# Two layer normalizations written as one subtract-and-multiply on GpSimd, in a gated two-layer transformer kernel

## The chip, the cores and the metric

The kernel runs on one core of one Trainium2 chip. A core has five engines that run their own instruction queues in order and meet only through semaphores: TensorE (PE: matrix multiplications and transposes into PSUM banks), VectorE (DVE), ScalarE (ACT), GpSimd (POOL) and SyncE (SP, which issues DMAs). The metric is the device time of one execution in microseconds, as the median of several runs; beside it stands one execution taken by the hardware profiler.

## What is computed

Input x has 8 sequences of 128 tokens with 128 features, and a context of the same shape. Four residual updates follow one another, each of them on a layer normalization of x without weights:

```python
x = x + tanh(g_xattn[0]) * L0_xattn(layernorm(x), ctx, ctx)   # 16 heads, causal
x = x + tanh(g_ffn[0])   * L0_ffn(layernorm(x))               # quantized gate/up/down
x = x + tanh(g_xattn[1]) * L1_xattn(layernorm(x), ctx, ctx)   # one head, causal, no weights
x = x + tanh(g_ffn[1])   * L1_ffn(layernorm(x))               # top-1 router, 8 experts, plus a residual MLP
```

with `layernorm(x) = (x - mean) / sqrt(var + 1e-5)` over the features. The last part normalizes once more with weights, chooses one of 8 experts for each token (each expert takes 128 tokens), runs the experts and adds a dense MLP.

## The kernel before

Tokens are in 8 blocks b = 0 to 7, one sequence each, with the 128 tokens of a block on the partitions and the features as columns: `x[:, b, :]` is a tile of 128x128 float32. The four parts are pipelined over the blocks: while one block is in the last part, later ones are still in the first. Nothing is scheduled at run time. For each engine a table of words (`PE_ORDER`, `ACT_ORDER`, `DVE_ORDER`, `POOL_ORDER`, `SP_ORDER`) lists the steps in the order in which the engine executes them, a step and a block in each word (`rstd_a:3`), and each step waits for the semaphores of what it needs. An engine that waits holds up all that is behind it in its table.

The names that matter here, with k = 0 for the feed-forward part (f), 1 for the second attention (a) and 2 for the router (e):

- Statistics: VectorE's `stats_f/a/e` and `aggr_f/a/e` (L711, L717) put mean and variance of a block into `mv[:, k, b, :]`.
- GpSimd's `rstd_f/a/e` (L351 to L355) adds the epsilon into `ve` and raises to the power -0.5 into `rs`; each instruction waits for the one before it. The router has a second addition (L353) and a second column in `rs`, since it is normalized twice.
- GpSimd's `shift_a` and `shift_e` (L366) compute `nmr = -mean * rstd`, one column.
- ScalarE's `norm_a` (L489) writes `ax[:, b % 2, :]`, and `norm_z` (L496) writes `z_tok[:, b, 0:P]`, as an activation with `rs` as scale and `nmr` as bias.
- TensorE transposes them: `turn_ax` (L1082) for the attention scores, `turn_z` (L1107) for the router's logits (L1112). ScalarE copies the transposes out of PSUM (L541, and `copy_at`, L563).
- Also on GpSimd: `mask0` to `mask3` (L340) zero the upper triangle of the first attention's probabilities, for which TensorE's `values` (L1008) waits; `scl_f` (L373, L375) makes the scale of the gate's tanh (`tanh_g`, ScalarE, L519); `scl_d` (L380); and `scatter` (L389), an indirect DMA of a block's `z_tok` rows into the experts' slots in DRAM, for which the indices come from `choose` and `place` on VectorE.
- VectorE's `step_f` (L735 to L738) needs `rstd_f`; `max_a` (L776), the row maxima of the second attention, stands behind it in VectorE's table.

After the last `turn_z`, the logits, the hidden layer of the residual MLP and the placement of blocks 4 to 7 follow, then scatters 4 to 7, the experts, and the output.

Of the kernel before, what the change touches and what calls it, by code (L numbers as in the profile page):

```python
# [10 lines left out]
ALU = mybir.AluOpType  # L11
ACT = mybir.ActivationFunctionType
AX = mybir.AxisListType

P = 128
NB = 8
# [25 lines left out]
def gated_flamingo(nc, a):  # L42
    ctx = ExitStack()
    with ctx:
        def sb(name, shape, dt=F32):
            return ctx.enter_context(nc.sbuf_tensor(name, shape, dt))

        def sem(name):
            return ctx.enter_context(nc.semaphore(name))

        def dram(name, shape, dt):
# [7 lines left out]
        x = sb("x", [P, NB, P])  # L59
# [54 lines left out]
        st = sb("st", [P, 3, NB, 6])  # L114
        mv = sb("mv", [P, 3, NB, 2])
        rs = sb("rs", [P, 3, NB, 2])
        nmr = sb("nmr", [P, 3, NB])
        ve = sb("ve", [P, 3, NB, 2])
        res = sb("res", [P, 2, NB])
        fx = sb("fx", [P, 2, P])  # L120
# [7 lines left out]
        ax = sb("ax", [P, 2, P])  # L128
# [4 lines left out]
        z_tok = sb("z_tok", [P, NB, P + 1])  # L133
# [36 lines left out]
            st_ready exp_done masked pv_done o_copied ot_ready c_norm ct_ready ct_copied wo_ready x1_done  # L170
            f_var f_rstd f_inv f_scl round_ready fqt_ready fqt_copied gate_ready up_ready
            tanh_g gate_read up_read ft_ready d_scl ftr_ready ftt_ready ftt_copied down_ready x2_done
            a_var a_rstd ax_ready axt_ready axt_copied as_ready asc_ready p_done pt_ready
            pt_copied av_ready x3_done
            e_var e_rstd z_ready zt_ready at_ready lg_ready lg_copied x4_done
            lg_max g_exp onehot_ready loc_ready loc_read idx_ready coef_ready
            r1_ready rh_ready put_out disp_in0 disp_in1 tok_ready dt_ready dt_copied
            h_ready h_done y_ready y_done moe_out moe_in0 moe_in1 r2_ready x5_done x6_done
# [1 line left out]
        s = {n: sem(n) for n in names}  # L180
# [88 lines left out]
        def _(g):  # L269
            steps = [0]  # L270

            def then(ins):
                steps[0] += 1
                ins.then_inc(s["pool_step"], 1)
                g.wait_ge(s["pool_step"], steps[0])
# [3 lines left out]
            def mark(key, ins):  # L279
                steps[0] += 1  # L280
                written[key] = steps[0]
                ins.then_inc(s["pool_step"], 1)

            def needs(key):
                g.wait_ge(s["pool_step"], written[key])
# [60 lines left out]
            def rstd(k, var_sem):  # L346
                def step(b):
                    m, v_ = mv[:, k, b], ve[:, k, b]
                    n = 2 if k == 2 else 1
                    g.wait_ge(s[var_sem], b + 1)  # L350
                    then(g.tensor_scalar(v_[:, 0:1], m[:, 1:2], EPS, None, ALU.add))  # L351
                    if k == 2:
                        then(g.tensor_scalar(v_[:, 1:2], v_[:, 0:1], EPS_IN, m[:, 1:2], ALU.mult,  # L353
                                             ALU.add))
                    ins = g.tensor_tensor(rs[:, k, b, 0:n], v_[:, 0:n], half_neg[:, 0:n], ALU.pow)  # L355
                    if k == 0:
                        ins.then_inc(s["f_rstd"], 1)
                    else:
                        mark((k, "rstd", b), ins)
                return step  # L360

            def shift(k, out_sem):
                def step(b):
                    n = 1 if k == 2 else 0
                    needs((k, "rstd", b))
                    g.tensor_scalar(nmr[:, k, b:b + 1], mv[:, k, b, 0:1], rs[:, k, b, n:n + 1],  # L366
                                    -1.0, ALU.mult, ALU.mult).then_inc(s[out_sem], 1)
                return step

            def scl_f(b):  # L370
                g.wait_ge(s["f_inv"], b + 1)
# [11 lines left out]
            def scatter(b):  # L383
                g.wait_ge(s["idx_ready"], GROUP_OF[b] + 1)
                if b == 0:
# [10 lines left out]
                        
                        "rstd_f": rstd(0, "f_var"),
                        "scl_f": scl_f, "scl_d": scl_d,
                        "rstd_a": rstd(1, "a_var"), "shift_a": shift(1, "a_rstd"),
                        "rstd_e": rstd(2, "e_var"), "shift_e": shift(2, "e_rstd"),  # L400
                        "scatter": scatter}
            steps_of.update({f"mask{u}": mask_unit(u) for u in range(NU)})
            for name, b in POOL_ORDER:
# [3 lines left out]
            for e in range(E):  # L407
                g.wait_ge(s["y_done"], e + 1)
                g.indirect_dma_start(  # L409
                    out=moe_dram, out_offset=bass.IndirectOffsetOnAxis(ap=tok_i[:, e:e + 1], axis=0),  # L410
# [5 lines left out]
        def _(act):  # L416
# [41 lines left out]
            def exp_unit(u):  # L458
                def step(b):
                    n = NU * b + u  # L460
                    act.wait_ge(s["st_ready"], n + 1)
                    if n >= NPR:
                        act.wait_ge(s["pv_done"], n - NPR + 1)
                    act.activation(pr[:, n % NPR, :, :],  # L464
                                   unit_bank("scores_t", u, b)[:, :].rearrange(
                                       "p (j q) -> p j q", j=HU),
                                   ACT.Exp, scale=float(DK) ** -0.5).then_inc(s["exp_done"], 1)
                return step
# [12 lines left out]
                act.copy(c_t[:, b % 2, :], bank[BANK["turn_c", b]][:, 0:P]).then_inc(  # L481
                    s["ct_copied"], 1)

            def norm(k, out, rstd_sem, used_sem, out_sem):
                def step(b):
                    act.wait_ge(s[rstd_sem], b + 1)
                    if b >= 2:
                        act.wait_ge(s[used_sem], b - 1)
                    act.activation(out[:, b % 2, :], x[:, b, :], ACT.Identity,  # L489
                                   bias=nmr[:, k, b:b + 1],  # L490
                                   scale=rs[:, k, b, 0:1]).then_inc(s[out_sem], 1)
                return step

            def norm_z(b):
                act.wait_ge(s["e_rstd"], b + 1)
                act.activation(z_tok[:, b, 0:P], x[:, b, :], ACT.Identity, bias=nmr[:, 2, b:b + 1],  # L496
                               scale=rs[:, 2, b, 1:2]).then_inc(s["z_ready"], 1)


            def round_f(b):  # L500
                act.wait_ge(s["f_inv"], b + 1)
# [64 lines left out]
            def copy_lg(b):  # L566
# [5 lines left out]
                        "copy_nm": copy_nm, "copy_o": copy_o, "copy_ct": copy_ct,  # L572
                        "round_f": round_f, "copy_fq": copy_fq, "tanh_g": tanh_g,
                        "round_ft": round_ft, "copy_ft": copy_ft,
                        "norm_a": norm(1, ax, "a_rstd", "axt_ready", "ax_ready"),
                        "copy_ax": copy_ax, "exp_a": exp_a, "copy_pt": copy_pt,
                        "norm_z": norm_z, "copy_at": copy_at, "copy_lg": copy_lg}
            steps_of.update({f"exp{u}": exp_unit(u) for u in range(NU)})
            for name, b in ACT_ORDER:
                steps_of[name](b)  # L580

            for n in range(2 * NC):
                half, k = n // NC, n % NC
# [604 lines left out]
def order(text):  # L1188

    return [(name, int(b)) for name, b in (word.split("@")[0].split(":") for word in text.split())]  # L1190


def banks(text):
# [52 lines left out]
    copy_nm:4 tanh_g:0 exp3:3 round_f:1 copy_o:3 copy_q:6 exp0:4 round_ft:0 copy_fq:1 copy_v:3  # L1246
    exp1:4 tanh_g:1 exp2:4 copy_ct:3 copy_k:7 copy_x:7 copy_nm:5 exp3:4 round_f:2 round_ft:1
    copy_o:4 copy_q:7 exp0:5 copy_ft:0 copy_fq:2 exp1:5 tanh_g:2 exp2:5 copy_ft:1 copy_ct:4
    round_f:3 copy_nm:6 exp3:5 norm_a:0 round_ft:2 copy_o:5 copy_fq:3 copy_ax:0 copy_ft:2
    round_f:4 exp0:6 copy_ct:5 tanh_g:3 exp1:6 exp2:6 copy_nm:7 copy_fq:4 exp3:6 tanh_g:4  # L1250
    exp_a:0 round_ft:3 copy_o:6 copy_pt:0 exp0:7 exp1:7 exp2:7 copy_ft:3 round_f:5 round_ft:4
    exp3:7 copy_ct:6 copy_fq:5 copy_ft:4 tanh_g:5 copy_o:7 norm_a:1 norm_a:2 copy_ax:1 norm_a:3
    copy_ax:2 norm_z:0 copy_ct:7 exp_a:1 copy_ax:3 exp_a:2 copy_pt:1 round_ft:5 exp_a:3
    copy_at:0 copy_ft:5 copy_lg:0 round_f:6 copy_pt:2 round_f:7 copy_fq:6 copy_pt:3 copy_fq:7
    tanh_g:6 norm_z:1 norm_a:4 copy_at:1 copy_ax:4 copy_lg:1 norm_z:2 norm_a:5 tanh_g:7
    round_ft:6 exp_a:4 copy_at:2 copy_ft:6 copy_lg:2 copy_ax:5 round_ft:7 copy_pt:4 norm_z:3
    exp_a:5 copy_ft:7 copy_at:3 copy_pt:5 norm_a:6 copy_lg:3 norm_z:4 copy_ax:6 copy_at:4
    norm_a:7 exp_a:6 copy_lg:4 copy_ax:7 copy_pt:6 norm_z:5 exp_a:7 copy_at:5 copy_pt:7
    copy_lg:5 norm_z:6 copy_at:6 norm_z:7 copy_lg:6 copy_at:7 copy_lg:7""")
DVE_ORDER = order("""  # L1260
    stats0:0 aggr0:0 stats0:1 aggr0:1 norm0:0 stats0:2 aggr0:2 stats0:3 norm0:1 aggr0:3 stats0:4
    norm0:2 aggr0:4 stats0:5 aggr0:5 stats0:6 aggr0:6 stats0:7 aggr0:7 norm0:3 norm0:4 norm0:5
# [24 lines left out]
    add_bo:7 mask0:0 mask1:0 mask2:0 make_zeros:0 make_routing:0 mask3:0 mask0:1 mask1:1 mask2:1  # L1287
    mask3:1 mask0:2 mask1:2 mask2:2 rstd_f:0 mask3:2 scl_f:0 mask0:3 mask1:3 mask2:3 rstd_f:1
    scl_f:1 mask3:3 scl_d:0 mask0:4 rstd_f:2 mask1:4 mask2:4 scl_f:2 mask3:4 scl_d:1 rstd_f:3
    scl_f:3 mask0:5 mask1:5 rstd_a:0 shift_a:0 mask2:5 mask3:5 scl_d:2 rstd_f:4 scl_f:4 mask0:6  # L1290
    mask1:6 mask2:6 mask3:6 rstd_a:1 shift_a:1 scl_d:3 rstd_f:5 mask0:7 mask1:7 mask2:7 scl_f:5
    rstd_a:2 shift_a:2 mask3:7 rstd_e:0 rstd_a:3 shift_a:3 rstd_f:6 shift_e:0 scl_d:4 scl_f:6
    scl_d:5 rstd_f:7 rstd_e:1 rstd_a:4 shift_a:4 shift_e:1 rstd_e:2 rstd_a:5 shift_e:2 shift_a:5
    scl_f:7 scl_d:6 rstd_e:3 shift_e:3 scl_d:7 rstd_a:6 shift_a:6 rstd_e:4 shift_e:4 rstd_a:7
    shift_a:7 rstd_e:5 shift_e:5 scatter:0 scatter:1 rstd_e:6 shift_e:6 rstd_e:7 shift_e:7
    scatter:2 scatter:3 scatter:4 scatter:5 scatter:6 scatter:7""")


# [43 lines left out]
```

## Time and profile before

| | |
|---|---|
| median of 3 runs | 164.79 us (164.42 to 164.83) |
| profiled execution | 164.3 us, of which the span of the profile is 162.6 us |
| busy: PE, DVE, ACT, POOL | 134.2, 105.1, 93.4, 88.2 us |
| granted TensorE clock, mean | 0.923 |

The busy time is the sum over an engine's instructions and says nothing of who waits for whom. For that the profile has three views: the chain of work that ended last, followed back from the last instruction to what released it; the table of waits; and the instructions in order of time, each with the idle time ahead of it and what ended it.

### The profile page before, as it was taken

How to read it: one execution, taken by the hardware profiler on the slowest of the kernel's cores; microseconds unless marked ns; L12 is line 12 of the kernel's file. 1: busy time of each engine (PE TensorE's matmuls, PEld its weight loads, DVE VectorE, ACT ScalarE, POOL GpSimd, SP SyncE). 2: the span in 40 equal slices, each digit the busy share in tenths (PEclk: the TensorE clock that was granted, in tenths of full speed). 3: DMA queues.
4: the chain of work that ended last, by engine and by line, in shares of the span. 5: the costliest groups of instructions: out<-in, count | busy, mean ns of one | idle time of the engine just before them, and what ended most of it. 6: DMA issues, size and time to landing. Idle time of an engine off the chain costs nothing.

```text
span 162.6 us, 4195 instructions
## 1 busy us (share of the span) xinstructions
PE 134.2 (83%) x1438; PEld 100.8 (62%) x1438; DVE 105.1 (65%) x359; ACT 93.4 (57%) x234; POOL 88.2 (54%) x200
## 2 busy tenths in 40 slices
PE   0799999999999899899886865968289729999990
PEld 0796977676858567474554534845144218998990
DVE  2455992995669798989996896684148416223344
ACT  0172439527483867868896977956354863666000
POOL 2489969608173664737887587377754500355400
PEclk9999999999999999999999997585557995999998
DMA  5950130401900048002920000000000040000143
GB/s 119 297 213 4 10 125 4 133 26 16 359 27 0 0 143 371 14 0 60 387 83 0 0 0 2 0 6 16 16 29 14 21 130 0 20 23 26 32 129 131
DMA packets 6117, 12.15 MB, mean 75 GB/s; under 512 B 876, under 2 KB 4360, under 8 KB 5840
## 3 DMA queue, kind: packets, MB, share of 16 engines
q1 hardware_dynamic: 5008, 10.33, 18.8%
q0 software_dynamic: 512, 0.76, 1.5%
q10 hardware_dynamic: 576, 0.79, 1.3%
q8 instruction: 12, 0.20, 0.5%
q14 instruction: 9, 0.07, 0.1%
HBM read 9.47 MB, written 2.63 MB: 74 GB/s over the span
## 4 chain that ended last, share of the span: by engine, by line
PE 48%; POOL 18%; DVE 10%; issue 9%; DMA 9%; ACT 3%; POOLq 0%; ACTq 0%; DVEq 0%; SPq 0%
POOL rs L355 6%; PE bank L930 6%; PE bank L1170 5%; PE bank L974 5%; PE bank L993 5%; PE bank L947 4%; PE bank L970 4%; PE bank L1181 4%; PE bank L1008 4%; POOL disp_dram L389 3%; DMA wk<-wk_in 2%; POOL ve L351 2%; POOL pr L340 2%; PE bank L1064 2%; DMA disp<-disp_dram 2%
## 5 line engine op out<-in xcount | busy, mean ns | idle before, releaser
L340 POOL TENSOR_SCALAR_AFFINE_SELECT pr<-pr 128x512 f32<-128x512 f32 x32 | 20.2, 647 | 14.2 <-ACT pr L464 14.1
L679 DVE TENSOR_REDUCE nmax<-bank 128x4 f32<-128x512 f32 x32 | 20.1, 683 | 2.8 <-PE bank L974 2.6
L464 ACT ACTIVATE pr<-bank 128x512 f32<-128x512 f32 x32 | 18.1, 597 | 6.6 <-PE bank L993 6.5
L409 POOL DMA_INDIRECT moe_dram<-zeros,tok_i x8 | 7.8, 970 | 16.7 <-DVE zeros L885 15.5
L355 POOL TENSOR_TENSOR rs<-ve,half_neg 128x1 f32<-128x1 f32 (+1 forms) x24 | 14.9, 622 | 2.0
L930 PE MATMUL bank<-ctx_t,wk 128*128 128x128 f32 x64 | 11.1, 335 | 5.2 <-DMA wk<-wk_in 5.2
L1008 PE MATMUL bank<-pr,v_st 128*32 128x128 f32 x256 | 12.8, 283 | 1.5 <-POOL pr L340 1.4
L596 ACT ACTIVATE h_t<-bank,cols 128x128 f32<-128x128 f32 x32 | 9.1, 368 | 8.1 <-PE bank L1170 8.1
L930 PEld LDWEIGHTS bank<-ctx_t,wk 128*128 128x128 f32 x64 | 10.2, 244 | 5.3 <-DMA wk<-wk_in 5.2
L389 POOL DMA_INDIRECT disp_dram<-z_tok,put_i x8 | 8.2, 1021 | 6.3 <-DVE put_i L823 3.6
L974 PEld LDWEIGHTS bank<-k,q 9*128 9x128 f32 x256 | 7.9, 186 | 3.4 <-issue 3.4
L1170 PE MATMUL bank<-xn_t,iw 128*128 128x128 f32 x64 | 9.7, 306 | 0.0
L993 PE MATMUL bank<-q,k 9*128 9x128 f32 x256 | 9.3, 281 | 0.4 <-DVE nmax L679 0.4
L1008 PEld LDWEIGHTS bank<-pr,v_st 128*32 128x32 f32 x256 | 5.4, 108 | 6.6 <-issue 2.5
L974 PE MATMUL bank<-k,q 9*128 9x128 f32 x256 | 9.4, 283 | 0.0
L1170 PEld LDWEIGHTS bank<-xn_t,iw 128*128 128x128 f32 x64 | 9.1, 221 | 0.4 <-issue 0.4
L1132 PE MATMUL bank<-a_t,w_res 128*128 128x512 f32 x16 | 9.1, 718 | 0.0
L351 POOL TENSOR_SCALAR ve<-mv 128x1 f32<-128x1 f32 x24 | 5.7, 238 | 6.2 <-DVE mv L717 4.9
L1181 PE MATMUL bank<-ow,h_t 128*128 128x128 f32 x64 | 8.7, 278 | 0.3 <-ACT h_t L596 0.3
L947 PE MATMUL bank<-xn_t,wq 128*128 128x128 f32 x64 | 8.9, 285 | 0.0
L885 DVE TENSOR_TENSOR zeros<-bank,rows 128x128 f32<-128x128 f32 x8 | 2.3, 292 | 10.2 <-PE bank L1181 10.2
L993 PEld LDWEIGHTS bank<-q,k 9*128 9x128 f32 x256 | 7.9, 186 | 1.5 <-issue 1.2
(174 smaller groups left out, 349.7 us busy)
## 6 DMA issues: line engine op xcount, KB each, us to landing
iw<-iw_in SPq DMA_DIRECT2D x1, 2048.0 KB, 9.1
ow<-ow_in SPq DMA_DIRECT2D x1, 2048.0 KB, 7.8
w_raw<-w_ffn_in SPq DMA_DIRECT2D x1, 768.0 KB, 7.8
rows<-rows_in SPq DMA_DIRECT2D x1, 576.0 KB, 4.9
disp_dram<-zeros SPq DMA_DIRECT2D x1, 516.0 KB, 4.7
disp<-disp_dram SPq DMA_DIRECT2D x2, 258.0 KB, 2.9
ctx_tok<-ctx_tok_in SPq DMA_DIRECT2D x1, 512.0 KB, 3.5
w_res<-w_res_in SPq DMA_DIRECT2D x1, 512.0 KB, 3.9
```

The costliest lines, as they stand in the source:

```text
L340: g.affine_select(out=pr[:, n % NPR, :, :], in_=pr[:, n % NPR, :, :], compare_op=ALU.is_ge, fill=0.0, base=0, pattern=[[0, HU], [1, P]], c ...
L355: ins = g.tensor_tensor(rs[:, k, b, 0:n], v_[:, 0:n], half_neg[:, 0:n], ALU.pow)
L389: g.indirect_dma_start(out=disp_dram, out_offset=bass.IndirectOffsetOnAxis(ap=put_i[:, b:b + 1], axis=0), in_=z_tok[:, b, :], in_offset=No ...
L464: act.activation(pr[:, n % NPR, :, :], unit_bank("scores_t", u, b)[:, :].rearrange("p (j q) -> p j q", j=HU), ACT.Exp, scale=float(DK) ** ...
L679: v.tensor_reduce(nmax[:, b % 2, HU * u:HU * u + HU], unit_bank("scores", u, b)[:, :].rearrange("p (j k) -> p j k", j=HU), AX.X, ALU.max, ...
L930: last = pe.matmul(o[:, P * j:P * j + P], wk[:, j, :], ctx_t[:, tokens(b)], start=True, stop=True)
L947: last = pe.matmul(o[:, P * j:P * j + P], wq[:, j, :], xn_t[:, tokens(b)], start=True, stop=True)
L974: last = pe.matmul(unit_bank("scores", u, b)[:, P * j:P * j + P], q4[group_rows(u), j, tokens(b)], k4[group_rows(u), j, tokens(b)], start= ...
L993: last = pe.matmul(unit_bank("scores_t", u, b)[:, P * j:P * j + P], k4[group_rows(u), j, tokens(b)], q4[group_rows(u), j, tokens(b)], star ...
L1008: last = pe.matmul(o[SLOT * j:SLOT * j + SLOT, P * u:P * u + P], v_st[:, b, HU * u + j, :], pr[:, n % NPR, j, :], start=True, stop=True)
L1170: last = pe.matmul(bank[e % 2][:, P * k:P * k + P], iw[:, e, P * k:P * k + P], d_t[:, e, :], start=True, stop=True)
L1181: last = pe.matmul(bank[4 + e % 2][:, 0:P], h_t[:, e % 2, k, :], ow[:, e, k, :], start=(k == 0), stop=(k == NC - 1))
```

## The change

`shift_a` and `shift_e` on GpSimd and `norm_a` and `norm_z` on ScalarE are removed. In their place GpSimd has `norm_a` and `norm_z`: one `tensor_scalar` on the 128x128 tile with the mean and the reciprocal deviation as column operands, subtract and then multiply. They stand in GpSimd's table where the shifts stood. `nmr` and the semaphores `a_rstd` and `e_rstd` are gone. The wait that keeps `ax` from being overwritten before it is transposed moves with `norm_a` from ScalarE to GpSimd. The tables of the other three engines are the same.

```diff
-            def shift(k, out_sem):
-                def step(b):
-                    n = 1 if k == 2 else 0
-                    needs((k, "rstd", b))
-                    g.tensor_scalar(nmr[:, k, b:b + 1], mv[:, k, b, 0:1], rs[:, k, b, n:n + 1],
-                                    -1.0, ALU.mult, ALU.mult).then_inc(s[out_sem], 1)
-                return step
+            def norm_a(b):
+                needs((1, "rstd", b))
+                if b >= 2:
+                    g.wait_ge(s["axt_ready"], b - 1)
+                g.tensor_scalar(ax[:, b % 2, :], x[:, b, :], mv[:, 1, b, 0:1], rs[:, 1, b, 0:1],
+                                ALU.subtract, ALU.mult).then_inc(s["ax_ready"], 1)
+
+            def norm_z(b):
+                needs((2, "rstd", b))
+                g.tensor_scalar(z_tok[:, b, 0:P], x[:, b, :], mv[:, 2, b, 0:1], rs[:, 2, b, 1:2],
+                                ALU.subtract, ALU.mult).then_inc(s["z_ready"], 1)
...
-            def norm(k, out, rstd_sem, used_sem, out_sem):
-                def step(b):
-                    act.wait_ge(s[rstd_sem], b + 1)
-                    if b >= 2:
-                        act.wait_ge(s[used_sem], b - 1)
-                    act.activation(out[:, b % 2, :], x[:, b, :], ACT.Identity,
-                                   bias=nmr[:, k, b:b + 1],
-                                   scale=rs[:, k, b, 0:1]).then_inc(s[out_sem], 1)
-                return step
-
-            def norm_z(b):
-                act.wait_ge(s["e_rstd"], b + 1)
-                act.activation(z_tok[:, b, 0:P], x[:, b, :], ACT.Identity, bias=nmr[:, 2, b:b + 1],
-                               scale=rs[:, 2, b, 1:2]).then_inc(s["z_ready"], 1)
...
-    rstd_a:2 shift_a:2 mask3:7 rstd_e:0 rstd_a:3 shift_a:3 rstd_f:6 shift_e:0 scl_d:4 scl_f:6
+    rstd_a:2 norm_a:2 mask3:7 rstd_e:0 rstd_a:3 norm_a:3 rstd_f:6 norm_z:0 scl_d:4 scl_f:6
```

GpSimd's queue at blocks 4 and 5 of the second attention and 1 and 2 of the router, ending with `scl_f` for block 7. Before, with the shifts as `nmr`:

```order
L351 TENSOR_SCALAR ve<-mv 128x1
L355 TENSOR_TENSOR rs<-ve,half_neg 128x1
L366 TENSOR_SCALAR nmr<-mv,rs 128x1 x2
L351 TENSOR_SCALAR ve<-mv 128x1
L353 TENSOR_SCALAR ve<-ve,mv 128x1
L355 TENSOR_TENSOR rs<-ve,half_neg 128x2
L351 TENSOR_SCALAR ve<-mv 128x1
L355 TENSOR_TENSOR rs<-ve,half_neg 128x1
L366 TENSOR_SCALAR nmr<-mv,rs 128x1 x2
L373 TENSOR_SCALAR fa<-w_step,fa 128x1
```

The same place in the changed kernel:

```order
L350 TENSOR_SCALAR ve<-mv 128x1
L354 TENSOR_TENSOR rs<-ve,half_neg 128x1
L365 TENSOR_SCALAR ax<-x,mv,rs 128x128
L370 TENSOR_SCALAR z_tok<-x,mv,rs 128x128
L350 TENSOR_SCALAR ve<-mv 128x1
L352 TENSOR_SCALAR ve<-ve,mv 128x1
L354 TENSOR_TENSOR rs<-ve,half_neg 128x2
L350 TENSOR_SCALAR ve<-mv 128x1
L354 TENSOR_TENSOR rs<-ve,half_neg 128x1
L370 TENSOR_SCALAR z_tok<-x,mv,rs 128x128
L365 TENSOR_SCALAR ax<-x,mv,rs 128x128
L376 TENSOR_SCALAR fa<-w_step,fa 128x1
```

Each shift of one column has become an operation on 128 columns, ahead of the same successors.

ScalarE's queue at the same blocks, from the gate's tanh of block 6 (`sg`) to that of block 7. Before:

```order
L519 ACTIVATE sg<-bank,fa 128x512
L496 ACTIVATE z_tok<-x,nmr,rs 128x128
L489 ACTIVATE ax<-x,nmr,rs 128x128
L563 ACTIVATE a_t<-bank,cols 128x128
L541 ACTIVATE ax_t<-bank 128x128
L568 COPY lg<-bank 128x10
L496 ACTIVATE z_tok<-x,nmr,rs 128x128
L489 ACTIVATE ax<-x,nmr,rs 128x128
L519 ACTIVATE sg<-bank,fa 128x512
```

And in the changed kernel:

```order
L507 ACTIVATE sg<-bank,fa 128x512
L551 ACTIVATE a_t<-bank,cols 128x128
L529 ACTIVATE ax_t<-bank 128x128
L556 COPY lg<-bank 128x10
L507 ACTIVATE sg<-bank,fa 128x512
```

The four activations that waited for a shift are gone; the copies and the tanh keep their order.

## Rows read from the trace of the kernel before

**Rows 1.** Chain that ended last, 60 to 124 us: start us, us, what

```profile
66.15 0.27 POOL nmr L366
66.42 0.60 POOL pr L340
...
83.01 0.27 POOL nmr L366
...
86.45 0.27 POOL nmr L366
...
87.79 0.22 DVE fa L735
...
94.68 0.50 POOL nmr L366 x2
...
97.74 0.50 POOL nmr L366 x2
98.24 0.28 POOL fa L373
...
98.84 0.13 ACT sg L519
...
107.09 0.30 POOL nmr L366
...
110.31 0.05 POOL nmr L366
...
115.39 0.27 POOL nmr L366
...
117.55 0.50 ACT z_tok L496
```

**Rows 2.** Waits, 80 to 121 us: who for whom, us in total, times, longest

```profile
ACT z_tok L496 <- POOL nmr L366: 6.5, 7, 2.7
...
PE bank L1107 <- ACT z_tok L496: 6.4, 5, 2.8
```

**Rows 3.** Stretch 100 to 121 us: its length, busy PE, PEld, DVE, ACT, POOL, clock, DMA

```profile
100.00:121.00 21.00, 14.94 (x68) 10.92 (x69) 11.47 (x54) 12.93 (x39) 13.51 (x29) 0.58 0.04 12
```

**Rows 4.** GpSimd's groups by form: count, busy us, mean ns of one, idle before

```profile
L340 POOL TENSOR_SCALAR_AFFINE_SELECT pr<-pr 128x512 f32<-128x512 f32 x32 | 20.2, 647 | 14.2 <-ACT pr L464 14.1
...
L366 POOL TENSOR_SCALAR nmr<-mv,rs 128x1 f32<-128x1 f32 x16 | 4.2, 267 | 1.4
...
L334 POOL TENSOR_TENSOR x<-x,rows 128x128 f32<-128x128 f32 x8 | 3.5, 456 | 0.2 <-DVE xn L637 0.2
L375 POOL TENSOR_SCALAR fa<-fa,w_step 128x1 f32<-128x1 f32 x8 | 2.7, 335 | 0.0
L373 POOL TENSOR_SCALAR fa<-w_step,fa 128x1 f32<-128x1 f32 x8 | 2.4, 303 | 5.2 <-DVE fa L738 5.2
...
L329 POOL TENSOR_SCALAR rows<-rows,tg 128x128 f32<-128x128 f32 x1 | 0.6, 627 | 0.0
...
L288 POOL TENSOR_SCALAR_AFFINE_SELECT ident<-ident 128x128 f32<-128x128 f32 x1 | 0.3, 282 | 0.3 <-POOL ident L287 0.3
```

**Rows 5.** GpSimd in order of time: start, us, instruction, idle before it and releaser

```profile
78.73 0.30 POOL L351 TENSOR_SCALAR ve<-mv 128x1 f32<-128x1 f32 x1 [0.53 <-DVE mv L717]
...
90.04 0.28 POOL L380 TENSOR_SCALAR fa<-fa,w_step 128x1 f32<-128x1 f32 x1 [0.91 <-DVE fa L766]
...
102.20 0.31 POOL L380 TENSOR_SCALAR fa<-fa,w_step 128x1 f32<-128x1 f32 x1 [1.28 <-DVE fa L766]
...
105.58 0.23 POOL L351 TENSOR_SCALAR ve<-mv 128x1 f32<-128x1 f32 x1 [0.75 <-DVE mv L717]
...
117.25 0.26 POOL L366 TENSOR_SCALAR nmr<-mv,rs 128x1 f32<-128x1 f32 x1
...
118.01 1.10 POOL L389 DMA_INDIRECT disp_dram<-z_tok,put_i  x1 [0.49 <-issue]
```

**Rows 6.** TensorE in order of time: the transposes of ax for blocks 1 and 2

```profile
85.54 0.61 PE L1082 MATMUL bank<-ident,ax 128*128 128x128 f32 x2
```

More of the change, by code:

```diff
@@ L116, in gated_flamingo @@
         rs = sb("rs", [P, 3, NB, 2])
-        nmr = sb("nmr", [P, 3, NB])
         ve = sb("ve", [P, 3, NB, 2])
@@ L172, in gated_flamingo @@
             tanh_g gate_read up_read ft_ready d_scl ftr_ready ftt_ready ftt_copied down_ready x2_done
-            a_var a_rstd ax_ready axt_ready axt_copied as_ready asc_ready p_done pt_ready
+            a_var ax_ready axt_ready axt_copied as_ready asc_ready p_done pt_ready
             pt_copied av_ready x3_done
-            e_var e_rstd z_ready zt_ready at_ready lg_ready lg_copied x4_done
+            e_var z_ready zt_ready at_ready lg_ready lg_copied x4_done
             lg_max g_exp onehot_ready loc_ready loc_read idx_ready coef_ready
@@ L398, in _ @@
                         "scl_f": scl_f, "scl_d": scl_d,
-                        "rstd_a": rstd(1, "a_var"), "shift_a": shift(1, "a_rstd"),
-                        "rstd_e": rstd(2, "e_var"), "shift_e": shift(2, "e_rstd"),
+                        "rstd_a": rstd(1, "a_var"), "norm_a": norm_a,
+                        "rstd_e": rstd(2, "e_var"), "norm_z": norm_z,
                         "scatter": scatter}
@@ L574, in _ @@
                         "round_ft": round_ft, "copy_ft": copy_ft,
-                        "norm_a": norm(1, ax, "a_rstd", "axt_ready", "ax_ready"),
                         "copy_ax": copy_ax, "exp_a": exp_a, "copy_pt": copy_pt,
-                        "norm_z": norm_z, "copy_at": copy_at, "copy_lg": copy_lg}
+                        "copy_at": copy_at, "copy_lg": copy_lg}
             steps_of.update({f"exp{u}": exp_unit(u) for u in range(NU)})
@@ L1248 @@
     copy_o:4 copy_q:7 exp0:5 copy_ft:0 copy_fq:2 exp1:5 tanh_g:2 exp2:5 copy_ft:1 copy_ct:4
-    round_f:3 copy_nm:6 exp3:5 norm_a:0 round_ft:2 copy_o:5 copy_fq:3 copy_ax:0 copy_ft:2
+    round_f:3 copy_nm:6 exp3:5 round_ft:2 copy_o:5 copy_fq:3 copy_ax:0 copy_ft:2
     round_f:4 exp0:6 copy_ct:5 tanh_g:3 exp1:6 exp2:6 copy_nm:7 copy_fq:4 exp3:6 tanh_g:4
     exp_a:0 round_ft:3 copy_o:6 copy_pt:0 exp0:7 exp1:7 exp2:7 copy_ft:3 round_f:5 round_ft:4
-    exp3:7 copy_ct:6 copy_fq:5 copy_ft:4 tanh_g:5 copy_o:7 norm_a:1 norm_a:2 copy_ax:1 norm_a:3
-    copy_ax:2 norm_z:0 copy_ct:7 exp_a:1 copy_ax:3 exp_a:2 copy_pt:1 round_ft:5 exp_a:3
+    exp3:7 copy_ct:6 copy_fq:5 copy_ft:4 tanh_g:5 copy_o:7 copy_ax:1
+    copy_ax:2 copy_ct:7 exp_a:1 copy_ax:3 exp_a:2 copy_pt:1 round_ft:5 exp_a:3
     copy_at:0 copy_ft:5 copy_lg:0 round_f:6 copy_pt:2 round_f:7 copy_fq:6 copy_pt:3 copy_fq:7
[L1255 to L1259, printed above, removed]
+    tanh_g:6 copy_at:1 copy_ax:4 copy_lg:1 tanh_g:7
+    round_ft:6 exp_a:4 copy_at:2 copy_ft:6 copy_lg:2 copy_ax:5 round_ft:7 copy_pt:4
+    exp_a:5 copy_ft:7 copy_at:3 copy_pt:5 copy_lg:3 copy_ax:6 copy_at:4
+    exp_a:6 copy_lg:4 copy_ax:7 copy_pt:6 exp_a:7 copy_at:5 copy_pt:7
+    copy_lg:5 copy_at:6 copy_lg:6 copy_at:7 copy_lg:7""")
 DVE_ORDER = order("""
@@ L1289 @@
     scl_f:1 mask3:3 scl_d:0 mask0:4 rstd_f:2 mask1:4 mask2:4 scl_f:2 mask3:4 scl_d:1 rstd_f:3
-    scl_f:3 mask0:5 mask1:5 rstd_a:0 shift_a:0 mask2:5 mask3:5 scl_d:2 rstd_f:4 scl_f:4 mask0:6
-    mask1:6 mask2:6 mask3:6 rstd_a:1 shift_a:1 scl_d:3 rstd_f:5 mask0:7 mask1:7 mask2:7 scl_f:5
-    rstd_a:2 shift_a:2 mask3:7 rstd_e:0 rstd_a:3 shift_a:3 rstd_f:6 shift_e:0 scl_d:4 scl_f:6
-    scl_d:5 rstd_f:7 rstd_e:1 rstd_a:4 shift_a:4 shift_e:1 rstd_e:2 rstd_a:5 shift_e:2 shift_a:5
-    scl_f:7 scl_d:6 rstd_e:3 shift_e:3 scl_d:7 rstd_a:6 shift_a:6 rstd_e:4 shift_e:4 rstd_a:7
-    shift_a:7 rstd_e:5 shift_e:5 scatter:0 scatter:1 rstd_e:6 shift_e:6 rstd_e:7 shift_e:7
+    scl_f:3 mask0:5 mask1:5 rstd_a:0 norm_a:0 mask2:5 mask3:5 scl_d:2 rstd_f:4 scl_f:4 mask0:6
+    mask1:6 mask2:6 mask3:6 rstd_a:1 norm_a:1 scl_d:3 rstd_f:5 mask0:7 mask1:7 mask2:7 scl_f:5
+    rstd_a:2 norm_a:2 mask3:7 rstd_e:0 rstd_a:3 norm_a:3 rstd_f:6 norm_z:0 scl_d:4 scl_f:6
+    scl_d:5 rstd_f:7 rstd_e:1 rstd_a:4 norm_a:4 norm_z:1 rstd_e:2 rstd_a:5 norm_z:2 norm_a:5
+    scl_f:7 scl_d:6 rstd_e:3 norm_z:3 scl_d:7 rstd_a:6 norm_a:6 rstd_e:4 norm_z:4 rstd_a:7
+    norm_a:7 rstd_e:5 norm_z:5 scatter:0 scatter:1 rstd_e:6 norm_z:6 rstd_e:7 norm_z:7
     scatter:2 scatter:3 scatter:4 scatter:5 scatter:6 scatter:7""")
```

## The prediction

> **What bounds the kernel now.** I read the chain of work that ended last first, since the shares of busy time say only that TensorE is busy over most of the span. From 78.7 us to the last normalization at 118 us that chain runs mainly through GpSimd, and the rows that interest us are the small ones called nmr, the shift `-mean*rstd` that the change removes [rows 1]. The reader should see how many of them stand on the chain: those of blocks a0, a2, a3 (a for the second attention, e for the router), then pairs at 94.68 and 97.74, then three between 107 and 111, then 115.39. The table of waits says the same from the other side: ScalarE stood 6.5 us for nmr before the router's normalization, and TensorE 6.4 us for z_tok [rows 2]. In the stretch 100 to 121 us GpSimd is busy 13.51 of 21 us and TensorE has a granted clock of 0.58, so for most of it the lower of its two levels of 1.2 and 2.4 GHz, in a stretch in which it often stands still [rows 3]. So in this stretch the end is set by GpSimd's row of small dependent instructions, and not by ScalarE, which the change relieves.
>
> **The change part by part.** ScalarE loses 16 activations of about 0.5 us (0.50 for the last one, [rows 1]), 8 us of work in all. GpSimd loses 16 shifts of 0.267 us and gains 16 operations of 128x128 elements, whose duration I call D. No such operation (two steps, two column operands, 128 columns) is in the trace. Its nearest row is the `tensor_scalar` on a 128x128 tile with one column operand and one step, 0.627 us [rows 4]. The second step and second column cost 0.335 against 0.303 on one column, 0.03 more. So **D = 0.66 us**. From below: the affine select takes 0.282 us for 128 columns and 0.647 for 512, that is 0.95 ns a column; on top of the 0.335 of the small two-step form this gives 0.335 + 127 x 0.00095 = 0.456, which is also what the addition of two 128x128 tiles takes. From above: the one-step form costs (627-303)/127 = 2.55 ns a column; if the second step costs that again, D = 0.66 + 0.32 = 0.98. It can't be under the 0.267 of the same instruction on one column. I take 0.66 since it rests on the same operation and the same tile.
>
> Where an nmr stands on the chain and something else follows on GpSimd, each costs D - 0.267 = 0.39 us more. I follow them in the order of the program.
> - a0: behind its shift (66.15) stands the mask of the first attention (66.42), for which TensorE waits, and the chain goes on without slack [rows 1]: +0.39.
> - a1: the next dependent GpSimd instruction stood 0.53 us waiting for VectorE [rows 5]; 0.39 fits in it: 0.
> - a2 and a3: the chain runs rs, nmr, mask, rstd of e0, rstd of a3, nmr, rstd of f6, and then VectorE's step_f at 87.79 [rows 1]: +0.78. VectorE works in order, and the row maxima of attentions 1 to 3 stand behind step_f, so all of this arrives: now +1.17.
> - e0: behind it GpSimd waits 0.91 us for VectorE [rows 5]: 0.
> - a4 and e1, then e2 and a5: both pairs are on the chain without idle time between [rows 1]: +1.56. Behind the second pair stands scl_f for block 7 (98.24 to 98.52), for which ScalarE's tanh of the gate waits. Before, ScalarE came to that tanh only at 98.84, 0.28 after it could have (with 0.04 for the signal), because its two normalizations stood ahead of it. That gap is what ScalarE's relief gives back on the path: -0.28. Now +2.45.
> - e3 and a6: idle times of 1.28 and 0.75 us, both ended by VectorE, take them up [rows 5]: 0.
> - e4, a7, e5, e6: from 105.58 to 117.28 GpSimd waits for nobody but its own instructions and the two scatters: +1.56. Now +4.01.
> - e7: before, from the start of nmr (117.25, [rows 5]) to the end of the activation (117.55 + 0.50 = 118.05, [rows 1]) 0.80 us; now one operation of D: 0.66, thus -0.14.
>
> Sum: 11 x 0.39 - 0.28 - 0.14 = **+3.9 us**. As a formula it is 12 x D - 4.0 us, which the other cases use. After e7 nothing changes: the transpose, logits and the placement of the last blocks follow as before, and scatters 2 and 3, which also move, are done before the last indices come (the first starts 4.4 us later than at 118.01 [rows 5], the second ends near 125, and scatter 4 stood at the end of a path that is itself 3.9 us later).
>
> The added wait: norm_a for block b waits on GpSimd until TensorE has transposed block b-2, since ax has two buffers; behind it stand the rstd steps of later blocks. Only a3 is near. It needs the transpose of a1, which TensorE did at 85.54, the first of two within 0.61 us [rows 6]; that stands behind the last mask of the first attention, so it comes 0.78 us later and is over by 86.9 at the latest. The normalization of a3 can start at 86.45 + 0.78 = 87.2. The wait costs 0, with 0.3 us in hand. The ScalarE work removed has no other place where it ended a wait on the chain: its copies and exponentials wait for VectorE or TensorE there, and those are late by GpSimd's lateness.
>
> **The rivals.** (1) *GpSimd streams the tile*, D = 0.456 from the affine select: 12 x 0.456 - 4.0 = +1.5 us, 166.3 us. For it speaks that its masks do so; against it, that the 0.627 row is a tensor_scalar and doesn't. The Trainium skill, page GPSIMD Engine Reference, section 4.1 (Engine selection), says that one-input elementwise work on GpSimd "is roughly line-rate"; with the clock of 1.2 GHz in its section 1 that is an estimated 0.11 us for 128 columns, D = 0.44 and a sum of +1.3 us. The 0.627 us row of this trace disagrees with that rule.
> (2) *The second step costs as much as the first*, D = 0.98: +7.8, and 0.2 more at a1, where the 0.53 us no longer hide it: +8.0 us, 172.8 us. The one-column rows (0.303 to 0.335) speak neither way, since there a column costs nothing.
> (3) *Faster: ScalarE's standing in line was what cost.* At the router's normalization ScalarE waits 6.5 us in order, with copies and exponentials behind. If the new operation costs little more than the shift, each link GpSimd-ScalarE-TensorE becomes GpSimd-TensorE. By the formula this decides at D = 0.33; at the floor of 0.267 it gives -0.8 us, 164.0 us. Against it are all three wide GpSimd rows [rows 4].
> (4) *It moves nothing*: the slack beside the chain is larger than read, or the scatter of the last blocks hides it; 164.8 us. Against it, GpSimd's wait for the last indices before scatter 4 follows the last normalization itself.
>
> **How the numbers follow.** The profiled execution took 164.3 us with a span of 162.6; the sum gives 168.2 for it. It lies 0.5 below the median of 164.79, so the median becomes 164.8 + 3.9 = **168.7 us**. Chances: D near 0.66 (0.55 to 0.80), 0.54; rival 1, 0.17; rival 2, 0.17; rival 3, 0.07; rival 4, 0.05. The range goes from 166.1 (just under rival 1) to 172.8 (rival 2). A change of 0.3% is about what a measurement of this kernel can tell from none. Slower by more than that 0.88, within it 0.05, faster 0.07.
>
> **What would show it.** In the changed kernel's profile the two new GpSimd groups (ax and z_tok, x8 each) have a mean near 660 ns; a mean of 460 or 980 decides for rivals 1 or 2 at once. GpSimd's busy time should rise by 16 x 0.39 = 6 us, ScalarE's fall by 8. The step_f at 87.79 should come near 89.0, the tanh at 98.84 near 101.3, the last z_tok end at about 122 instead of 118.05, and the stretch behind it keep its length. ScalarE's waits for nmr are gone, and TensorE's for z_tok name GpSimd and are longer than 6.4 us. I am wrong if the mean is right and the last z_tok comes much under 121: then an idle time that I read as closed was open. Were it later than 123, the low clock of TensorE would have spread over the longer waits, which I priced at nothing.

## The result and the profile after

The changed kernel takes **169.06 us** (median of 5 runs, 168.88 to 169.83) against 164.83 us (median of 5 runs) for the kernel before beside it: a ratio of 1.0267, 95% interval 1.0244 to 1.0290. It is slower by 4.2 us; 168.7 was forecast, in a range of 166.1 to 172.8. The profiled execution has a span of 168.1 us; it is the longest of the five, the others have 167.1 to 167.4.

The two new groups on GpSimd, in the view of its groups by form (count, busy us, mean ns of one, idle before), which answer to [rows 4]:

```profile
L365 POOL TENSOR_SCALAR ax<-x,mv,rs 128x128 f32<-128x128 f32 x8 | 6.5, 816 | 0.8
L370 POOL TENSOR_SCALAR z_tok<-x,mv,rs 128x128 f32<-128x128 f32 x8 | 6.5, 814 | 0.5
```

One takes 0.815 us, not 0.66. GpSimd's busy time went from 88.2 to 97.1 us, ScalarE's from 93.4 to 87.0, a fall of 6.4 where 8 was forecast. The waits between 80 and 125 us (who for whom, us in total, times, longest), beside [rows 2], whose window ends at 121:

```profile
PE bank L1094 <- POOL z_tok L370: 8.7, 7, 2.9
...
ACT sg L507 <- POOL fa L376: 2.7, 1, 2.7
```

TensorE waits for z_tok as before, now for GpSimd and longer, and ScalarE stands 2.7 us at the gate's tanh of block 7: its relief has become a wait. The chain that ended last, in order of time, beside [rows 1]:

```profile
65.70 0.82 POOL ax L365
66.52 0.61 POOL pr L339
...
83.15 0.82 POOL ax L365
...
87.04 0.82 POOL ax L365
...
88.83 0.23 DVE fa L722
...
95.76 0.82 POOL ax L365
96.58 0.79 POOL z_tok L370
...
99.72 0.05 POOL z_tok L370
...
100.50 0.81 POOL ax L365
101.31 0.31 POOL fa L376
...
109.93 0.85 POOL z_tok L370
...
111.84 0.81 POOL ax L365
...
114.21 0.78 POOL z_tok L370
...
119.31 0.82 POOL z_tok L370
...
121.74 0.79 POOL z_tok L370
```

The reader should see the same chain as before, with each small nmr replaced by a wide operation. The last normalization ends at 122.53 instead of 118.05.

### The profile page after: what moved, and what is told of

It reads as the page before. It is cut to its first block, busy times and chain, and to the rows that moved or that the text cites. A ratio compares the mean times of both kernels' runs of the same rounds, so it can differ in the third digit from the quotient of the medians.

```text
span 168.1 us, 4179 instructions
## 1 busy us (share of the span) xinstructions
PE 135.5 (81%) x1438; PEld 101.8 (61%) x1438; DVE 105.6 (63%) x359; ACT 87.0 (52%) x218; POOL 97.1 (58%) x200
## 4 chain that ended last, share of the span: by engine, by line
PE 46%; POOL 22%; issue 9%; DVE 9%; DMA 8%; ACT 2%; POOLq 0%; DVEq 0%; ACTq 0%
POOL rs L354 6%; PE bank L917 5%; PE bank L1157 5%; PE bank L961 5%; PE bank L980 5%; PE bank L934 4%; PE bank L957 4%; PE bank L995 3%; POOL ax L365 3%; PE bank L1168 3%; POOL disp_dram L392 3%; POOL z_tok L370 2%; POOL ve L350 2%; DMA wk<-wk_in 2%; POOL pr L339 2%
## 5 line engine op out<-in xcount | busy, mean ns | idle before, releaser
L1094 PE MATMUL bank<-ident,z_tok 128*128 128x128 f32 x8 | 3.3, 413 | 8.7 <-POOL z_tok L370 8.7
L1119 PE MATMUL bank<-a_t,w_res 128*128 128x512 f32 x16 | 9.9, 775 | 0.0
```

## The experiments

All times are medians beside runs of the kernel before on the same chip. The experiments are called run e1 to run e11. The names a0 to a7 and e0 to e7 without the word run are the places of the prediction: the normalization of that block for the second attention (a) or the router (e).

**Each half alone.** For run e1 only the words of the second attention change in GpSimd's and ScalarE's tables, for run e2 only those of the router, with a semaphore of its own for each producing engine. One line of GpSimd's table, first in run e1:

```diff
-    rstd_a:2 shift_a:2 mask3:7 rstd_e:0 rstd_a:3 shift_a:3 rstd_f:6 shift_e:0 scl_d:4 scl_f:6
+    rstd_a:2 norm_a:2 mask3:7 rstd_e:0 rstd_a:3 norm_a:3 rstd_f:6 shift_e:0 scl_d:4 scl_f:6
```

> Only the second attention's eight normalizations are moved to GpSimd (norm_a in the place of shift_a); the router's keep shift_e on GpSimd and the activation on ScalarE. Theory (GpSimd's own row sets the end; each wide operation of 0.815 us adds 0.45 to 0.56 us where something follows it on GpSimd's part of the chain): a0 0.56, a2 0.45, a3 0.45, a4 0.5, a5 0.5, a7 0.43, less about 0.15 for the tanh that ScalarE reaches sooner: +2.7 us against the kernel before. Rival (the cost comes from the router's part alone, where TensorE waits for z_tok): 0 to +0.5 us. Rival (relief of ScalarE counts): below 0.

The same line in run e2:

```diff
-    rstd_a:2 shift_a:2 mask3:7 rstd_e:0 rstd_a:3 shift_a:3 rstd_f:6 shift_e:0 scl_d:4 scl_f:6
+    rstd_a:2 shift_a:2 mask3:7 rstd_e:0 rstd_a:3 shift_a:3 rstd_f:6 norm_z:0 scl_d:4 scl_f:6
```

> Only the router's eight normalizations are moved to GpSimd (norm_z in the place of shift_e). Theory: e1 0.5, e2 0.5, e4 0.54, e6 0.55, less 0.15 at the tanh; e5 only 0.05, because the scatter behind it needs 0.6 to 0.7 us of preparation on GpSimd's queue that the wide operation hides; e0, e3 in slack; e7 0: +2.0 us. Rival (formula of the prediction with the measured 0.815 us, e5 paid in full): +2.6 us. Rival (relief of ScalarE counts): below +1.

Measured: run e1 167.19 against 164.74 us, ratio 1.0148 (1.0105 to 1.0191); run e2 166.65 us, 1.0131 (1.0090 to 1.0172). That is +2.4 and +1.9 us, near the +2.7 and +2.0 of the theory. The ratios add up to 1.028 beside the 1.0267 of the whole. Both halves cost, so neither the router alone nor a relief of ScalarE explains the result. For run e2 the +2.6 of the formula lies within the interval, so this run doesn't decide between it and the theory.

**Half the width.** The changed kernel with

```diff
-                g.tensor_scalar(ax[:, b % 2, :], x[:, b, :], mv[:, 1, b, 0:1], rs[:, 1, b, 0:1],
+                g.tensor_scalar(ax[:, b % 2, 0:64], x[:, b, 0:64], mv[:, 1, b, 0:1], rs[:, 1, b, 0:1],
                                 ALU.subtract, ALU.mult).then_inc(s["ax_ready"], 1)
```

and the same for z_tok. This kernel leaves out half of each normalization.

> The changed kernel, but norm_a and norm_z on GpSimd handle only columns 0 to 63; columns 64 to 127 of ax and z_tok are set to zero once at the start by VectorE, so half of each normalization is left out. Theory (the cost is the columns' time): one takes about 0.57 us instead of 0.815 (0.335 for one column, 3.8 ns for each further one), ten of them on the path save 0.245 each, 2.5 us: about +1.8 us against the kernel before. Rival (the cost is in longer links and wake-ups between the engines, not in the width): +4, as the changed kernel.

Measured: 166.65 against 164.74 us, 1.0118 (1.0086 to 1.0149): +1.9 us, as the theory has it. The groups on GpSimd:

```profile
L394 POOL TENSOR_SCALAR ax<-x,mv,rs 128x64 f32<-128x64 f32 x8 | 4.8, 602 | 0.8
L400 POOL TENSOR_SCALAR z_tok<-x,mv,rs 128x64 f32<-128x64 f32 x8 | 4.8, 597 | 0.5
```

With half the width goes over half of the loss (4.2 to 1.9 us). The links between the engines are as many as in the changed kernel, so they are not what this part of the loss comes from.

**What a wide operation consists of.** Ten extra instructions behind scatter 7, each waiting for the one before:

```diff
+            for w in (1, 32, 64, 128):
+                probe(w, m_, r_, ALU.subtract, ALU.mult)
+            for w in (1, 64, 128):
+                probe(w, r_, None, ALU.mult)
+            for w in (128,):
+                probe(w, 1.5, 0.5, ALU.subtract, ALU.mult)
+                probe(w, 0.5, None, ALU.mult)
+                probe(w, m_, 0.5, ALU.subtract, ALU.mult)
```

> The kernel before, with ten extra tensor_scalar instructions on GpSimd after scatter 7, where it is idle, each waiting for the one before: subtract and multiply with two column operands on 1, 32, 64 and 128 columns; multiply by one column operand on 1, 64, 128 columns; 128 columns with two constants, with one constant, and with one column and one constant. Theory (the second step costs a part per column): 0.34, 0.46, 0.57, 0.815 for the first four; 0.30, 0.46, 0.63 for the next; 0.8 for two constants if only the number of steps counts. Rival (a second column operand costs per column, not the second step): about 0.63 for two constants and for column and constant. The zeros were scattered long before, the extra work ends before the first expert's output: time as before, within 0.3 us.

The time of its one execution was 164.56 us, as before. The groups by form follow; two of them, the ones with constants alone, share a group, and one after the other they took 0.65 us (two steps) and 0.54 (one step):

```profile
L444 POOL TENSOR_SCALAR zp<-zq 128x128 f32<-128x128 f32 x2 | 1.2, 596 | 0.2
L444 POOL TENSOR_SCALAR zp<-zq,mv,rs 128x128 f32<-128x128 f32 x1 | 0.8, 792 | 0.1
L444 POOL TENSOR_SCALAR zp<-zq,mv 128x128 f32<-128x128 f32 x1 | 0.7, 726 | 0.1
L444 POOL TENSOR_SCALAR zp<-zq,rs 128x128 f32<-128x128 f32 x1 | 0.6, 603 | 0.1
L444 POOL TENSOR_SCALAR zp<-zq,mv,rs 128x64 f32<-128x64 f32 x1 | 0.6, 587 | 0.1
L444 POOL TENSOR_SCALAR zp<-zq,mv,rs 128x32 f32<-128x32 f32 x1 | 0.5, 492 | 0.1
L444 POOL TENSOR_SCALAR zp<-zq,rs 128x64 f32<-128x64 f32 x1 | 0.5, 451 | 0.1
L444 POOL TENSOR_SCALAR zp<-zq,mv,rs 128x1 f32<-128x1 f32 x1 | 0.4, 406 | 0.0
L444 POOL TENSOR_SCALAR zp<-zq,rs 128x1 f32<-128x1 f32 x1 | 0.3, 304 | 0.1
```

Two steps with two columns cost (792-406)/127 = 3.0 ns a column of the tile, one step with one column (603-304)/127 = 2.4 ns. So the second step and the second column operand together add 0.7 ns a column, not 0 and not 2.4, and the fixed part is 0.41 us, not 0.335. At 128 columns the second step adds 0.12 us (0.65 against 0.54), and each column operand about 0.07 (0.65, 0.73, 0.79). The 0.65 of two constants is near the rival's 0.63 and far from the theory's 0.8; the 0.73 of column and constant is midway between 0.63 and 0.8. So neither the number of steps alone nor the column operands alone sets the time: each costs something.

**Only where there is slack, and only where there is none.** `AP_SET` and `ZP_SET` are the blocks that GpSimd normalizes for the attention and for the router, first in run e5, then in run e6:

```diff
+AP_SET = (1, 6)
+ZP_SET = (0, 3, 5, 7)
...
+AP_SET = (0, 2, 3, 4, 5, 7)
+ZP_SET = (1, 2, 4, 6)
```

> The kernel before with only six of the sixteen normalizations moved to GpSimd, those that the traces put in GpSimd's idle time or behind which nothing is late: a1, a6, e0, e3, e5 (the scatter behind it prepares meanwhile) and e7. The other ten stay on ScalarE. Theory: the six wide operations add 6 x 0.55 = 3.3 us of GpSimd work and nothing to the end: 0 to +0.1 us. Rival (every wide operation on GpSimd costs its length, wherever it stands): +2 to +3 us. Rival (the prediction's formula, e5 paid): +0.5 us.

> The complement: a0, a2, a3, a4, a5, a7, e1, e2, e4 and e6 normalized on GpSimd, the six others on ScalarE as before. Theory: all of the changed kernel's loss, +4.2 to +4.8 us. Rival (cost by number): ten sixteenths of it, +2.7 us.

Measured: run e5 164.64 against 164.44 us, ratio 0.9997 (0.9974 to 1.0021), no difference. Run e6 170.00 us, 1.0338 (1.0290 to 1.0387), +5.6 us. Six of the sixteen wide operations are free, though they are as long as the others; the ten others carry the whole loss. That is the sharpest confirmation of the method: the reader can tell from profiles which of sixteen equal instructions will cost. Five of the six free places were forecast from the profile of the kernel before; the sixth, e5, was added from the profile of the changed kernel. Run e6 comes out above the 4.8 expected. Its profile has the last z_tok at 122.13, no later than in the changed kernel, and its interval overlaps that of run e8 below; whether the excess is real stays open.

**Taking the scatters out of the row.** If GpSimd's row sets the end, then the two scatters that stand in it ahead of block 6 should matter too.

```diff
-    shift_a:7 rstd_e:5 shift_e:5 scatter:0 scatter:1 rstd_e:6 shift_e:6 rstd_e:7 shift_e:7
-    scatter:2 scatter:3 scatter:4 scatter:5 scatter:6 scatter:7""")
+    shift_a:7 rstd_e:5 shift_e:5 rstd_e:6 shift_e:6 rstd_e:7 shift_e:7
+    scatter:0 scatter:1 scatter:2 scatter:3 scatter:4 scatter:5 scatter:6 scatter:7""")
```

> The kernel before, only with scatters 0 and 1 moved in GpSimd's table from ahead of rstd_e of block 6 to behind shift_e of block 7. They hold GpSimd from 111.26 to 113.86 us in the trace of before, while the router's statistics of block 6 are ready at 112.24 and those of block 7 at 114.41. Theory (GpSimd's row of small instructions sets the end): block 7's rstd can start at 114.5 instead of 115.74, its z_tok is ready 1.2 us sooner; all eight scatters still find their indices late: -1.2 us. Rival (the scatters then queue up ahead of scatter 4): 0.

> The changed kernel with the same move of scatters 0 and 1. Theory: there the statistics of both last blocks are ready long before GpSimd comes to them (its row is 4 to 5 us late), so all 2.6 us of the two scatters come off: +1.6 to +2.0 us against the kernel before instead of +4.2. Rival (the path is not on GpSimd there but on TensorE or VectorE): less than 1.2 us off.

Measured: run e7 164.49 us, 1.0006 (0.9983 to 1.0029); run e8 169.12 us, 1.0281 (1.0231 to 1.0331), where the changed kernel had 1.0267. Nothing was gained in either, and my theory missed both. In run e7, the end of GpSimd's row, TensorE's first placement row and VectorE's first placement instruction (`gl`):

```profile
115.56 0.26 POOL L386 TENSOR_SCALAR nmr<-mv,rs 128x1 f32<-128x1 f32 x1
...
120.62 0.97 POOL L423 DMA_INDIRECT disp_dram<-z_tok,put_i  x1 [0.30 <-issue]
123.39 0.97 POOL L423 DMA_INDIRECT disp_dram<-z_tok,put_i  x1 [1.80 <-DVE put_i L863]
...
119.73 0.29 PE L1161 MATMUL bank<-onehot_b,ones_b 128*128 128x8 bf16 x4
...
121.54 0.18 DVE L851 TENSOR_TENSOR gl<-bank,onehot_b 128x24 f32<-128x24 f32 x1 [2.20 <-issue]
```

The last nmr came 1.7 us sooner than [rows 5] have it (0.9 of it was there already where GpSimd took up the router's block 4, at 104.72 instead of 105.58, ahead of anything that had been moved). But VectorE's gl began 1.81 us after TensorE's first placement row (119.73), where in the kernel before it is 0.76, just before scatter 3 ended (120.62 + 0.97 = 121.59). In run e8 it is 1.85 us, and scatter 3 ends at 126.22 with gl at 126.18. So a new wait of 1.05 us took the place of most of what was removed. It doesn't explain all: gl was still 0.63 us sooner than before (121.54 against 122.17). Most of that was lost at the experts' first transposes:

```profile
132.73 0.66 PE L1160 MATMUL bank<-ident,disp 128*128 128x128 f32 x4 [3.51 <-DMA disp<-disp_dram]
...
132.20 1.97 PE L1201 MATMUL bank<-ident,disp 128*128 128x128 f32 x8 [3.68 <-DMA disp<-disp_dram]
```

The first row is of the kernel before, with a granted clock of 1.00; the second is of run e7, with 0.50. In run e7 the first four of its eight transposes took 1.13 us, and the first product of the experts began at 134.52, where before it was 134.59. So in this profile TensorE's clock, the rival that run e9 names, gave back about 0.5 us. Run e8 has a miss of its own: GpSimd stood 0.80 and 0.27 us waiting for VectorE's statistics of blocks 6 and 7, which the theory took to be long ready, and the last z_tok came 1.6 us sooner and not 2.6.

**Three scatters behind instead of four.**

```diff
-    shift_a:7 rstd_e:5 shift_e:5 scatter:0 scatter:1 rstd_e:6 shift_e:6 rstd_e:7 shift_e:7
-    scatter:2 scatter:3 scatter:4 scatter:5 scatter:6 scatter:7""")
+    shift_a:7 rstd_e:5 shift_e:5 scatter:0 rstd_e:6 shift_e:6 rstd_e:7 shift_e:7
+    scatter:1 scatter:2 scatter:3 scatter:4 scatter:5 scatter:6 scatter:7""")
```

> The kernel before, only scatter 1 moved in GpSimd's table from ahead of rstd_e of block 6 to behind shift_e of block 7; scatter 0 stays. Three scatters now follow the last shift instead of four as in e7. In e7 the last z_tok came sooner, but VectorE's first placement instruction began 1.0 us after TensorE's placement rows, at the moment at which scatter 3 ended. Theory (the scatters hold VectorE or what it waits for): with three scatters the last one ends near 120.3, before the placement is due, VectorE's instruction begins 0.1 to 0.2 us after TensorE's rows, and the time falls by 0.6 to 1.0 us. Rival (what is gained ahead of the last logits is given back by TensorE, whose clock comes back no sooner): the last z_tok 1 us sooner and the time within 0.3 us of before.

Measured: 163.73 against 164.70 us, 0.9943 (0.9914 to 0.9971). The rows of run e9:

```profile
120.13 0.98 POOL L423 DMA_INDIRECT disp_dram<-z_tok,put_i  x1 [0.30 <-issue]
...
120.86 0.29 PE L1161 MATMUL bank<-onehot_b,ones_b 128*128 128x8 bf16 x4
...
121.78 0.18 DVE L851 TENSOR_TENSOR gl<-bank,onehot_b 128x24 f32<-128x24 f32 x1 [1.29 <-issue]
```

Scatter 3 ends at 121.11, gl begins 0.92 us after the placement row, and the median falls by 1.0 us. The profiled execution, at 164.35 us the longest of the twelve, shows only 0.4 us of it: gl at 121.78 instead of 122.17. This fits with a scatter that holds up VectorE's instruction, or what it waits for. It is not shown how: in run e7, while scatter 1 ran (from 118.06 to 119.04), other VectorE instructions followed one another every 0.2 us. The mechanism stays open.

**The last two normalizations on VectorE.** There the same subtract and multiply is one `tensor_scalar`, which took 0.32 to 0.40 us in runs e10 and e11, and VectorE waits for GpSimd by then. The shifts and ScalarE's activations of these two blocks are taken out of the tables.

```diff
+            def norm_zv(b):
+                v.wait_ge(s["v_rstd"], z_sem(b)[1])
+                v.tensor_scalar(z_tok[:, b, 0:P], x[:, b, :], mv[:, 2, b, 0:1], rs[:, 2, b, 1:2],
+                                ALU.subtract, ALU.mult).then_inc(s["z_dve"], 1)
...
-    recip_a:6 max_a:7 x3:6 stats_e:6 aggr_e:6 recip_a:7 x3:7 stats_e:7 aggr_e:7 choose:6
+    recip_a:6 max_a:7 x3:6 stats_e:6 aggr_e:6 recip_a:7 x3:7 stats_e:7 aggr_e:7 norm_zv:6 norm_zv:7 choose:6
```

> As e9, and the router's normalization of blocks 6 and 7 on VectorE as one subtract and multiply (0.35 us there), behind aggr_e of block 7, without shift and activation for those two. Theory: the last link falls from 0.80 to 0.35 us plus a signal, 0.4 us more off than e9: -1.0 to -1.4 us against before. Rival (TensorE's clock gives it back): within 0.3 us of before.

> The kernel before with the router's normalization of blocks 6 and 7 on VectorE, scatters as before. Theory: shift 6 (0.35 us) and the last link (0.80 to 0.38) come off the path: -0.7 us. Rival (given back later): within 0.3 us.

Measured: run e11 163.71 us, 0.9950 (0.9921 to 0.9978), -1.0 us; run e10, with run e9's GpSimd table as well, **162.49 us**, 0.9886 (0.9844 to 0.9928), -2.2 us, faster than both kernels. In run e10 the last link reads

```profile
115.39 0.40 DVE L827 TENSOR_SCALAR z_tok<-x,mv,rs 128x128 f32<-128x128 f32 x1 [1.30 <-POOL rs L373]
...
119.92 0.18 DVE L851 TENSOR_TENSOR gl<-bank,onehot_b 128x24 f32<-128x24 f32 x1 [1.06 <-issue]
```

with the placement at 119.16, so gl is back at 0.76 us behind it. The rival that TensorE's clock gives all of it back, within 0.3 us, falls with runs e9 to e11; a part of it can go that way, as in run e7.

## Why the prediction was right, step by step

The mechanism stands: the end is set by GpSimd's row from 66 to 118 us, ScalarE's relief returns little, and the places that cost and those that don't are the forecast ones (runs e5 and e6), but for e5, which cost 0.05 us instead of 0.39. The sizes were off, D too low and what hangs on it too high, and they offset each other. The starts in the two profiles give each term; [rows 1] and [rows 5] have most of the starts of before.

| place | forecast, us | measured, us |
|---|---|---|
| a0 | 0.39 | 0.56 |
| a2 and a3 | 0.78 | 0.90 |
| a4 with e1, e2 with a5 | 1.56 | 2.00 |
| tanh of the gate, block 7 | -0.28 | -0.27 |
| e4, a7, e6 | 1.17 | 1.52 |
| e5 | 0.39 | 0.05 |
| e7 | -0.14 | 0.01 |
| a1, e0, e3, a6 | 0 | 0 |

- **D.** 0.66 was forecast and 0.815 measured. The step that failed is "the second step and second column cost 0.03 more": read on one column, it leaves out the 0.7 ns a column and 0.07 us of fixed time that run e4 shows. The value lies within the bounds 0.456 and 0.98, but just outside the 0.55 to 0.80 that the most likely case was given, and the affine select's rate (rival 1) was no guide to `tensor_scalar`. The Trainium skill's rule of one-input work at about line rate (GPSIMD Engine Reference, section 4.1, Engine selection) is contradicted by run e4's 2.4 ns a column for the form with one step and one column operand.
- **What a place costs.** With D = 0.815 the forecast D - 0.267 gives 0.55. That was measured at a0, e4 and e6, but 0.43 to 0.45 at a2, a3 and a7. At a3 and a7 the next instruction began 0.08 us after the end of nmr and now begins 0.02 to 0.03 us ahead of the end of the wide operation. Why it does so there and not at e4 and e6 is not shown.
- **e5 in full.** This was wrong. Behind it stands scatter 0, which before began 0.95 us after the start of nmr (111.26 against 110.31) and now 1.00 us after the start of the normalization:

```profile
114.17 0.81 POOL L370 TENSOR_SCALAR z_tok<-x,mv,rs 128x128 f32<-128x128 f32 x1
115.17 1.26 POOL L392 DMA_INDIRECT disp_dram<-z_tok,put_i  x1 [0.18 <-POOL z_tok L370]
```

  The idle time between the two was 0.69 us behind the shift, 0.36 behind the half-width operation of run e3 (start to start 0.95) and 0.18 here, so what the queue does ahead of the scatter runs while the operation does. I had read that idle time as part of the row behind the normalization.
- **The formula** 12 D - 4.0 with the measured D would have given +5.8 us. The measured terms sum to 4.8. By the end of z_tok (122.53 - 118.05) it is 4.5: the changed kernel was 0.45 us ahead at a0 already, before its first changed instruction, and 0.16 us came in small amounts between the places. The median says 4.2. So 3.9 came near by luck in the sizes: too small a D met an e5 and links that were priced too high.
- **The slack places.** All four hold. At e3 the idle time shrank from 1.28 to 0.57 us and was not used up; at a1 nothing was left of the 0.53.

```profile
105.04 0.31 POOL L383 TENSOR_SCALAR fa<-fa,w_step 128x1 f32<-128x1 f32 x1 [0.57 <-DVE fa L753]
```

- **The wait for ax's buffer** cost nothing: a3's normalization began at 87.04, 0.1 us after its power ended (chain above), as before.
- **The stretch behind z_tok** was to keep its length. In the profiled executions it went from 44.55 to 45.57 us. Up to the load of the experts' rows it kept it: SyncE issues that load at 134.53 instead of 130.03, 4.50 us later, as z_tok was 4.48 later. Behind the load the transposes began 4.89 us later and the first product of the experts 5.35 later (139.94 against 134.59):

```profile
137.62 1.97 PE L1147 MATMUL bank<-ident,disp 128*128 128x128 f32 x8 [3.08 <-DMA disp<-disp_dram]
```

  TensorE had a granted clock of 0.50 in these eight transposes, where the kernel before had 1.00 in its first four (0.66 us, above). The prediction priced the clock at nothing. It need not come from the change: the profile of run e5, as fast a kernel as the one before, has the same 1.97 us at 0.50 there. The other four executions of the changed kernel are 0.7 to 1.0 us shorter and have no profile, so how much of this belongs to the change stays open.

## What to carry to other kernels

Moving work from a loaded engine to one with more idle time pays only if that engine isn't the one whose row of small dependent steps sets the end; a share of busy time doesn't tell, the chain of waits does, and it tells instruction by instruction (six of sixteen equal operations were free, the ten others cost it all). A wide elementwise operation on GpSimd should be priced from its own form, steps, column operands and width, not from a one-column sibling. When the last link of a chain is being shortened, look for the engine that is idle there: the same subtract and multiply that took 0.8 us on GpSimd took 0.32 to 0.40 on VectorE, and in the place of shift and activation for the last two blocks it made the kernel before 1.0 us faster (run e11).

## What the runs showed of the hardware

- On GpSimd a `tensor_scalar` in float32 costs 2.4 ns a column with one step and one column operand, on 0.30 us of fixed time, and 3.0 ns with two steps and two column operands, on 0.41 us; at 128 columns a constant in the place of a column operand saves about 0.07 us (run e4).
- What stands ahead of the first indirect DMA on GpSimd's queue runs beside an instruction of GpSimd that is still at work: 0.95 us from start to start behind a 0.27 us operation (before), 0.95 behind a 0.59 us one (run e3), 1.00 behind a 0.81 us one (after). Ahead of scatter 2 it is shorter: 0.76 us from start to start behind the 0.26 us shift, with 0.49 of it idle, and 0.98 behind the wide operation, with 0.17 idle.
- With four indirect DMAs in a row, VectorE's placement instruction began 1.05 us later behind TensorE's first placement row than in the kernel before, just before the end of the fourth (run e7; 1.09 in run e8); with three, 0.16 us later (run e9). The cause is open.
- TensorE's eight transposes of the experts' rows, after 3.08 us (after) and 3.68 us (run e7) without work, took 1.97 us at a granted clock of 0.50, the first four 1.13 us in run e7; in the kernel before, after 3.51 us, the first four took 0.66 us at 1.00.
